# First stage of a sandwich layer by single token tiles, with row scales by a power on GpSimd

### What is the reference?

```python
def _layernorm(x, axis=-1, eps=1e-5):
    m = jnp.mean(x, axis=axis, keepdims=True)
    v = jnp.var(x, axis=axis, keepdims=True)
    return (x - m) / jnp.sqrt(v + eps)
# attention: b=4, n=4096, 1024 wide, 16 heads of 64, causal
x = rmsnorm(tokens, norm_w)
q = x @ Wq; k, v = jnp.split(x @ Wkv, 2, axis=-1)
attn = softmax(causal(q @ k.T * 64 ** -0.5)); out = attn @ v
out = sigmoid(x @ Wg) * out          # one gate for each token and head
attention = out @ Wout
# feed-forward, weights int32 times 1/127, 3072 hidden
h = silu(x @ wg.T) * (x @ wu.T); ffn = h @ wd.T
# the layer
x = x + _layernorm(attention(_layernorm(x)))
x = x + _layernorm(ffn(_layernorm(x)))
```

### Which lines change?

The first stage goes by single tiles for tiles 0 to 3 and by pairs from tile 4 on. VectorE still takes statistics; the row scale is now a power of -0.5 on GpSimd, placed in its program among the weight conversions, and ScalarE's square root is gone. Three of four transposed copies are ScalarE's, two tiles behind the normalized rows; one of four is VectorE's. Projections are cut into chunks of a half piece that follow single transposes. An exp on ScalarE stands at the start of its program. The gates' reciprocal becomes a power of -1 on GpSimd. The first scores stand before the last Q projection and wait for the pieces that they read. The loads of the norm weight and of the masks stand later in the queue.

```diff
@@ -63,6 +63,33 @@
 FFN_SEQ = {u: n for n, u in enumerate(_ffn)}
 NFIRST_UNITS = 7
 
+STAT_GROUPS = [(t, 1) for t in range(4)] + [(t, 2) for t in range(4, NTILE, 2)]
+ACT_COPIES = [t for t in range(NTILE) if t % 4 != 2]
+DVE_COPIES = [t for t in range(NTILE) if t % 4 == 2]
+
+
+def first_index(kind, p):
+    return PIECES_FIRST.index((kind, p))
+
+
+def group_of_tile(t):
+    return t if t < 4 else 4 + (t - 4) // 2
+
+
+def chunks_after(t):
+
+    s, k = divmod(t - 6, 4)
+    if s < 0 or s >= NSB:
+        return []
+    if k == 0:
+        return [("k", s, 0), ("k", s, 1)]
+    if k == 1:
+        return [("v", s, 0)]
+    if k == 2:
+        return [("v", s, 1), ("gate", s, 0)]
+    return [("q", s // 2, 0), ("q", s // 2, 1)] if s % 2 else []
+
+
...
@@ -264,7 +295,7 @@
             return ps[:, 6, 0:260].rearrange("p (s h c) -> p s h c", s=2, h=2)
 
         def piece_bank(g, n):
-            return 5 if g == 0 and n % 2 else 7
+            return 5 if g == 0 and n % 2 == 0 else 7
 
 
         @block.sync
@@ -303,14 +334,15 @@
                     dst = gub[what[1]][:, 0 if what[0] == "gate" else 1, :]
                 sp.dma_start(out=dst, in_=wbf[:, f % 2, :]).then_inc(w_st[f % 2], 16)
 
-            sp.dma_start(out=xt[:, 0, :], in_=x_tile(0)).then_inc(x_ld[0], 16)
-            sp.dma_start(out=normw[:], in_=normw_in).then_inc(const_in, 16)
-            sp.dma_start(out=masks[:], in_=masks_in).then_inc(const_in, 16)
+            for t in range(2):
+                sp.dma_start(out=xt[:, t, :], in_=x_tile(t)).then_inc(x_ld[t], 16)
             sp.dma_start(out=identb[:], in_=identb_in).then_inc(const_in, 16)
-            for t in range(1, 4):
+            for t in range(2, 4):
                 sp.dma_start(out=xt[:, t, :], in_=x_tile(t)).then_inc(x_ld[t], 16)
+            sp.dma_start(out=normw[:], in_=normw_in).then_inc(norm_in, 16)
             for u in range(3):
                 load_unit(u)
+            sp.dma_start(out=masks[:], in_=masks_in).then_inc(mask_in, 16)
             for t in range(4, NTILE):
                 if t >= 8:
                     sp.wait_ge(xn_ok, t - 7)
...
@@ -407,10 +439,52 @@
         @block.gpsimd
         def pool_program(p):
             p.memset(minus_half[:], -0.5)
+            p.memset(minus_one[:], -1.0)
             p.memset(vg[:, 0, :, 64:130:65], 1.0)
             p.memset(vg[:, 1, :, 64:130:65], 1.0).then_inc(ones_ok, 1)
-            p.wait_ge(const_in, 48)
+
+            def first_scales(gi, chain):
+                t, n = STAT_GROUPS[gi]
+                a, b = t % 8, t % 8 + n
+                p.wait_ge(stats_ok, gi + 1)
+                p.tensor_scalar(vr[:, a:b], mv[:, a:b, 1], 1.0 + EPS_R, EPS_R * EPS_L,
+                                ALU.mult, ALU.add)
+                p.tensor_scalar(nmx[:, a:b], mv[:, a:b, 0], -1.0, None,
+                                ALU.mult).then_inc(pool_chain, 1)
+                p.wait_ge(pool_chain, chain + 1)
+                if t >= 8:
+                    p.wait_ge(xn_ok, t + n - 8)
+                p.tensor_tensor(rs[:, a:b], vr[:, a:b],
+                                minus_half[:, 0:1].broadcast_to([128, n]),
+                                ALU.pow).then_inc(pool_chain, 1)
+                p.wait_ge(pool_chain, chain + 2)
+                p.tensor_tensor(nmr[:, a:b], nmx[:, a:b], rs[:, a:b],
+                                ALU.mult).then_inc(rs_ok, 1)
+                return chain + 2
+
+            def gate_values(chain):
+                gflat = gates[:].rearrange("p t h -> p (t h)")
+                p.wait_ge(gate_exp, 1)
+                p.tensor_scalar(gflat, gflat, 1.0, None, ALU.add).then_inc(pool_chain, 1)
+                p.wait_ge(pool_chain, chain + 1)
+                p.tensor_tensor(gflat, gflat, minus_one[:, 0:1].broadcast_to([128, NOWN * H]),
+                                ALU.pow).then_inc(gate_ok, 1)
+                return chain + 1
+
+            chain = 0
+            for gi in range(4):
+                chain = first_scales(gi, chain)
             for u, what in enumerate(WUNITS):
+                if u == 3:
+                    for gi in (4, 5):
+                        chain = first_scales(gi, chain)
+                elif u == 4:
+                    for gi in range(6, len(STAT_GROUPS)):
+                        chain = first_scales(gi, chain)
+                elif u == NFIRST_UNITS:
+                    chain = gate_values(chain)
+                if u == 0:
+                    p.wait_ge(norm_in, 16)
                 p.wait_ge(w_ld[u % 3], 16 * (u // 3 + 1))
                 src = stage[:, u % 3, :]
                 if what[0] == "w":
@@ -468,7 +542,6 @@
                                 rsr[:, 1, i:i + 1], ALU.add, ALU.mult).then_inc(xn2_ok, 1)
                 return chain
 
-            chain = 0
             for i in range(NOWN - 2):
                 chain = residual(i, chain)
                 if 5 <= i < 9:
...
@@ -498,13 +571,16 @@
 
         @block.tensor
         def pe_program(t):
+            def wait_copied(tile):
+                if tile in DVE_COPIES:
+                    t.wait_ge(xatt_dve, DVE_COPIES.index(tile) + 1)
+                else:
+                    t.wait_ge(xatt_act, ACT_COPIES.index(tile) + 1)
+
             def transposes(tile):
                 t.wait_ge(xn_ok, tile + 1)
                 if tile >= 4:
-                    if tile % 2 == 0:
-                        t.wait_ge(xatt_even, (tile - 4) // 2 + 1)
-                    else:
-                        t.wait_ge(xatt_odd, (tile - 4) // 2 + 1)
+                    wait_copied(tile - 4)
                 bank = tp_bank(tile)
                 for dc in range(DC):
                     i = t.transpose(bank[:, dc * 128:(dc + 1) * 128],
@@ -552,29 +628,35 @@
                     m.then_inc(gate_mm, 1)
 
 
-            t.wait_ge(const_in, 48)
-            for s in range(NSB + 1):
-                if s < NSB:
-                    for k in range(4):
-                        transposes(4 * s + k)
-                if s >= 1:
-                    t.wait_ge(xatt_even, 2 * s)
-                    t.wait_ge(xatt_odd, 2 * s)
-                    for n, (kind, p) in enumerate(PIECES_FIRST):
-                        if (p if kind != "q" else 2 * p + 1) == s - 1:
-                            project(0, n, 0)
-                            project(0, n, 1)
-                    gate_tiles(s - 1)
-
+            def first_chunk(kind, p, half):
+                if kind == "gate":
+                    gate_tiles(p)
+                    return
+                if kind == "k" and half == 0:
+                    t.wait_ge(xatt_dve, p + 1)
+                    t.wait_ge(xatt_act, 3 * (p + 1))
+                project(0, first_index(kind, p), half)
+
+            t.wait_ge(const_in, 16)
+            for tile in range(NTILE):
+                transposes(tile)
+                for kind, p, half in chunks_after(tile):
+                    first_chunk(kind, p, half)
             def scores(b):
                 g, nb = divmod(b, BATCHES_PER_GROUP)
-                if nb == 0:
-                    t.wait_ge(proj_ev, NPIECE * g + (NKQ if g else NPIECE))
+                if nb == 0 and g:
+                    t.wait_ge(proj_ev, NPIECE * g + NKQ)
                 if b == 0:
+                    wait_copied(NTILE - 2)
+                    wait_copied(NTILE - 1)
+                if b == 1:
                     t.wait_ge(gate_exp, 1)
                 for k in range(2):
                     tile = 2 * b + k
                     j, i = SLOT_TILES[2 * nb + k]
+                    if g == 0 and i == 0:
+                        t.wait_ge(proj_ev, max(first_index("k", j), first_index("q", j // 2),
+                                               first_index("v", NSB - 1) if j else 0) + 1)
                     half = i == 2 * j + 1
                     q0, nq = (256 * j + 128, 128) if half else (256 * j, 256)
                     for kk in range(2):
@@ -591,10 +673,11 @@
 
             def weighted(b):
                 g, nb = divmod(b, BATCHES_PER_GROUP)
-                if nb == 0:
+                if nb == 0 and g:
                     t.wait_ge(proj_ev, NPIECE * (g + 1))
-                    if g == 0:
-                        t.wait_ge(ones_ok, 1)
+                elif b == 0:
+                    t.wait_ge(ones_ok, 1)
+                    t.wait_ge(proj_ev, NPIECE)
                 for k in range(2):
                     tile = 2 * b + k
                     j, i = SLOT_TILES[2 * nb + k]
@@ -636,7 +719,12 @@
                                     xn2[:, i % 2, dc * 128:(dc + 1) * 128], identb[:])
                 m.then_inc(tp2_ok, 1)
 
+            for tile in range(NTILE, NTILE + 5):
+                for kind, p, half in chunks_after(tile):
+                    first_chunk(kind, p, half)
             scores(0)
+            for kind, p, half in chunks_after(NTILE + 5):
+                first_chunk(kind, p, half)
             for b in range(NBATCH):
```

(126 more changed lines are left out.)

### Where does the old version spend its time?

How to read it: one execution, slowest core, us unless ns; L and a number is a source line. 1 busy time by engine, 2 the same in 40 slices (tenths; PEclk the granted TensorE clock), 3 DMA queues, 4 the chain that set the end, 5 groups by cost and what they waited for, 6 DMA issues and landing times.

```text
span 1298.3 us, 31193 instructions; the slowest of 8 cores (1274.1 to 1298.3 us)
## 1 busy us (share of the span) xinstructions
PE 1222.6 (94%) x12544; PEld 720.5 (55%) x12544; DVE 465.5 (36%) x933; ACT 668.8 (52%) x764; POOL 258.6 (20%) x320
## 2 busy tenths in 40 slices
PE   2889999999999999999969898999999999999997
PEld 1664585776857667685745453444444444444443
DVE  5864224343333423333325655622211221122222
ACT  4665777888888888888856550111111111112111
POOL 2022212213121311320006487600000100010001
PEclk9777889999999999999979998999999999999999
DMA  8763443544445453541031225941344044314401
GB/s 265 216 205 108 152 151 97 188 132 155 152 133 176 140 183 121 175 153 28 9 104 38 72 83 153 319 147 49 130 146 146 36 145 160 114 49 162 149 31 65
DMA packets 70813, 170.03 MB, mean 131 GB/s; under 512 B 24208, under 2 KB 24464, under 8 KB 70672
## 3 DMA queue, kind: packets, MB, share of 16 engines
q1 hardware_dynamic: 70672, 168.04, 40.3%
HBM read 136.55 MB, written 27.26 MB: 126 GB/s over the span
## 4 chain that ended last, share of the span: by engine, by line
PE 86%; DVE 5%; POOL 3%; DMA 2%; issue 2%; SPq 1%; ACT 1%; DVEq 0%; POOLq 0%; ACTq 0%
PE ps L709 25%; PE ps L540 14%; PE ps L731 12%; PE ps L584 10%; PE ps L615 10%; PE ps L530 9%; PE ps L625 3%; DVE bst_sb L816 1%; POOL x L457 1%; DMA xt<-x 1%; DMA oall<-on 1%; PE ps L694 1%; PE ps L510 1%; DVE bsr L911 1%; PE ps L635 0%
## 5 line engine op out<-in xcount | busy, mean ns | idle before, releaser
L774 ACT ACTIVATE pt<-ps 128x1024 bf16<-128x1024 f32 x576 | 529.2, 974 | 132.8 <-PE ps L584 123.7
L709 PE MATMUL ps<-x2t,gu 128*128 128x512 bf16 x1536 | 334.4, 379 | 0.4 <-DVE x2t L931 0.4
L709 PEld LDWEIGHTS ps<-x2t,gu 128*128 128x128 bf16 x1536 | 149.5, 98 | 178.9 <-issue 0.5
L793 ACT ACTIVATE sil<-ps 128x512 bf16<-128x512 f32 x96 | 57.3, 597 | 301.1 <-PE ps L709 301.1
L540 PE MATMUL ps<-xatt,wsl 128*128 128x512 bf16 x768 | 204.9, 399 | 4.9 <-DVE kt L839 3.9
L615 PEld LDWEIGHTS ps<-vg,pt 128*128 128x128 bf16 x4352 | 170.4, 98 | 62.8 <-issue 35.2
L615 PE MATMUL ps<-vg,pt 128*128 128x65 bf16 x4352 | 186.9, 195 | 10.5 <-DVE on L903 8.1
L584 PE MATMUL ps<-qt,kt 64*128 64x256 bf16 (+1 forms) x2304 | 173.9, 271 | 2.5 <-ACT gates_sb L762 1.9
L731 PE MATMUL ps<-wd,hT 128*128 128x512 bf16 x720 | 156.1, 379 | 0.0
L987 DVE TENSOR_TENSOR hT<-sil,ps 128x512 bf16<-128x512 bf16 x96 | 66.0, 687 | 250.1 <-ACT sil L793 250.1
L530 PE MATMUL ps<-wsl,xatt 128*128 128x128 bf16 x2048 | 138.8, 224 | 0.3 <-DVE vg L845 0.2
(11 more groups left out here) (56 smaller groups left out, 626.6 us busy)
## 6 DMA issues: line engine op xcount, KB each, us to landing
gu<-gub SPq DMA_DIRECT2D x96, 512.0 KB, 3.5
xt<-x SPq DMA_DIRECT2D x32, 512.0 KB, 6.8
stage<-wqkv SPq DMA_DIRECT2D x24, 512.0 KB, 5.0
stage<-wgate SPq DMA_DIRECT2D x24, 512.0 KB, 6.2
stage<-wup SPq DMA_DIRECT2D x24, 512.0 KB, 6.5
gub<-wbf SPq DMA_DIRECT2D x48, 256.0 KB, 5.8
stage<-wdown SPq DMA_DIRECT2D x24, 512.0 KB, 5.9
rowbuf<-x SPq DMA_DIRECT2D x16, 512.0 KB, 4.2
```

Source lines behind the costliest of these rows:

```text
L709: m = t.matmul(ps[:, 2 * (n % 2) + w, :], gu[:, n % 4, w, dc, :], x2t[:, c, dc, :], start=(dc == 0), stop=(dc == DC - 1))
L774: a.activation(out=dst, in_=src, func=AF.Exp, scale=0.125)._wait_ge(qk_ok, tile + 1).then_inc(exp_ok, 1)
L793: a.activation(out=sil[:, n % 2, :], in_=ps[:, 2 * (n % 2), :], func=AF.Silu, scale=DEQ).then_inc(silu_ok, 1)
```

### What were the times without the change?

| what | us |
|---|---|
| time, median of three runs | 1285.22 |
| span of the profiled execution, slowest core (core 4) | 1298.3 |
| spans of its other cores | 1274.1 to 1288.3 |
| TensorE busy, of the span | 1222.6 (94%) |
| ScalarE busy | 668.8 (52%) |
| VectorE busy | 465.5 (36%) |
| GpSimd busy | 258.6 (20%) |

### Faster or slower?

Change in run time: +2.8%.

The changed kernel takes 1320.13 us (median) against 1284.01 us of the kernel before, 1.0284 times as long, interval 1.0265 to 1.0303. The ratio compares fast runs alone, as one of the four runs of the kernel before took 1470 us in a slower state of the chip. The prediction had 1268 us. All eight cores are longer: 1310.1 to 1317.1 us in the profiled execution. The rows here are of core 6, the slowest.

What follows compares the result with a forecast made beforehand. TensorE fills the kernel after the first 107 us, so the stage's savings should reach the end: 12 + 69.4 + 8 ends projections at about 89 us, some 15.5 saved, plus about 2, giving 1268 us, range 1256 to 1279.

Steps and rivals of the forecast that it cites:

- The gate power would hide: Gates' reciprocal as a power on GpSimd: has time until the first normalization and should hide; no duration given.
- the gain forecast for the first stage, the exp table and the early scores: Projections end at about 89 us against 104.7, some 15.5 us; table and early scores about 2 more.
- TensorE would start at about 12 us: Start of the first stage: single tiles let the first transposes begin at about 12 us instead of 21.
- About 8 us of holes, end of the projections at 89 us: First stage: about 8 us of early holes kept, as GpSimd's program order delays scales; 12 + 69.4 + 8, about 89.
- TensorE's work, put at 69.4 us: First stage: TensorE's busy time from 20 to 104 us, 69.4 us at clock 0.78, remains after the change.
- Table and early scores worth about 2 us: Behind the projections: removing the 1.28 us exp table load and starting the first scores earlier give about 2 us.
- The strongest way to a slower kernel: First stage: ScalarE waits for scale chains through GpSimd; first scores about 117 us, end 1296; slower by over 2%: 0.04.

### Why was the prediction wrong?

- **The gate power would hide: wrong, and this is nearly the whole measured loss.** The prediction gave GpSimd's power of -1 over the 256 gate columns no duration and let it run until the first normalization. It took 41.2 us in one instruction, where only 6 to 9 us lay between the gate exp and the first normalization of the kernel before. VectorE waited 35.5 us for it and TensorE 35.7 us for VectorE. With only this operation put back on VectorE, where the reciprocal takes 1.75 us, the changed kernel took 1285.1 us, about level with the 1283.0 us of the kernel before in the same series (1.0018, interval 1.0004 to 1.0031). With only this operation moved to GpSimd, the old kernel took 1319.9 us, as much as the whole change (1320.1 us). The main cause is shown from both sides. Of the 52 us between the forecast of 1268 and the result, the power is 35; the other 17 are the gain forecast for the first stage, the exp table and the early scores, which did not come.
- **The old trace held a warning of the power's size.** In the kernel before, GpSimd's power of 128x1 takes 0.57 us where its scalings of 128x1 take 0.22 us, so a power is dear even for one column. How it grows shows only after: 0.57 us for one column, 0.72 for two, 41.16 for 256, which is (41.16 - 0.72) / 254 = 0.159 us per column. The second column alone adds about 0.15 us. So 256 columns in one instruction could not be booked as one more small operation, and the prediction's sum had no term for them.
- **TensorE would start at about 12 us: right, and worth little.** The first transposes start at 10.05 us. But four single tiles are all that is there: the chain runs through the load of x until 21.65 us in the kernel after (22.17 before), and the statistics of the next pair wait for that load.
- **About 8 us of holes, end of the projections at 89 us: wrong.** TensorE's work, put at 69.4 us, was 64.5 us until 104; the 69.4 were read on the core of the kernel before that ran at the lowest clock (0.78), and cores 0 to 3 had 65.1 to 66.8. But TensorE stood idle for 39.5 us before transposes, of which 10 lie ahead of the first one, so the holes inside the stage were about 29 us and not 8. The projections ended at 101.4 us, but for the last of Q, which the change had put behind the first scores. The step that failed was to add up TensorE's busy time and a fixed amount for the beginning. The stage was paced by a closed chain: VectorE copies a K projection, only then takes the next statistics, on which GpSimd's scales, ScalarE's rows, the transposes and the next K projection depend, 9.5 us a turn for four tiles, and 11.0 to 11.6 in turns where the clock was lower. No engine's own work in a turn of 9.5 us is as long: TensorE is busy for 6.0 to 7.8 us, ScalarE for 7.5, VectorE for 7.4 to 7.9. The kernel before was no slower in this part, with 8.8 and 11.1 us in turn for four tiles (core 1), so the reordered stage gained nothing there. Moving VectorE's copies behind the next pair's statistics and means, with the gates' reciprocal on VectorE, opened the chain: 7.4 and 8.0 us in turn for four tiles, the gate exp at 83.4 to 85.9 us, and 1269.3 us, 15.8 us less than with that order left as it was and 13.7 us less than the kernel before. So most of the 17.5 us that the prediction gave the stage, the table and the early scores were to be had, but not with the order of the change.
- **Table and early scores worth about 2 us: the mechanism is there, its worth is not shown.** The gate exp starts without the 1.28 us table load, and the first scores (core 6: 101.3 us) stand ahead of it. As the time of the reordered stage came out level with the old one, these 2 us can't be told apart from the rest; they weren't tried alone.
- **The strongest way to a slower kernel named the wrong instruction.** It had ScalarE waiting for the scale chains through GpSimd, about a microsecond for each of 32 tiles. ScalarE did wait 33.6 us for them in the stage, but as part of the closed chain, and the first scores still came at 101.3 us instead of the 117 us named. The loss lay in the one long instruction behind the stage.

### What carries over to other kernels?

Cost an operation that moves to another engine by its columns on that engine, not by its count, and hold that cost against the room it has: here two columns of a power were 0.72 us, 256 were 41.2 us, and the room was 6 to 9 us. An engine whose program both feeds a pipeline and clears it can close a chain through the others when it puts the clearing first; add up one turn of that chain, not only the busy times. Here moving VectorE's copies behind the next statistics took four tiles from 9.5 us and more to 7.4 and 8.0 us in turn.

### What did the runs show of the hardware?

- GpSimd's power cost 0.159 us for each f32 column of 128 partitions between 2 and 256 columns, and 0.57 us for a single one; the small powers were of -0.5 and the large one of -1. Its add of 1.0 over the same 256 columns took 0.885 us. The ratio of the large power to VectorE's reciprocal is 41.16 / 1.753, about 23. The Trainium skill, in the page GPSIMD Engine Reference, section 4.1 Engine selection, advises VectorE for elementwise additions, multiplications and maxima, with GpSimd about twice as slow for two inputs and roughly at line rate for one. The add of one input took 0.885 us here against 0.28 to 0.94 us on VectorE, 0.28 on four of the eight cores, so there the measured factor of about 3 counts, and not the same rate. For the power the measured factor of 23 counts.
- TensorE's granted clock was 0.91 in the mean of 50 to 90 us with the closed chain (the changed kernel with the gates' reciprocal back on VectorE, core 1) and 1.00 with it opened (core 7); 1.00 is 2.4 GHz. On that core 1 one turn of the chain took 9.5 us, with eight transposes in 0.61 us and the K projection in 1.74 us, and the next 11.1 us, with 1.01 and 2.96 us: these 1.62 us more are the whole difference between the turns. The second turn began, behind an idle time of 2.02 us, with two microseconds at 0.50 (1.2 GHz); the turn after it began, behind one of 1.51 us, at 1.00. So in some turns a hole was followed by slower work too; that the holes brought the clock down is read from this order of events, and no run tried it alone.
